# One PSUM bank's causal masks by one matmul with a zero stride over the heads, written ahead of all scores of the step

## What was changed

`max_pass` writes the masks of half of its heads, which is one PSUM bank of 512 columns, with a single matmul: the mask is the moving operand with a zero stride over the heads, and the output is a view of the bank that takes the last 128 columns of each head. That is one matmul for two heads of 256 columns, or for four heads of 128. The scores of that bank follow. `scores` writes the masks of the first bank (first 128 of 256 columns of both heads) and those of the second (both heads of 128 columns) with one matmul each, ahead of its four score matmuls. Waits and signals are as they were.

```diff
--- before.py
+++ after.py
@@ -512,11 +512,14 @@
                 if s == 0 and g == 0:
                     pe.wait_ge(*stacked.at(it, STACK_DMAS * 16 * (a + 1)))
                 qt, heads, n = (1, range(4 * g, 4 * g + 4), S) if g < 4 else (0, range(8 * (g - 4), 8 * (g - 3)), P)
+                half = len(heads) // 2
+                q0 = s * S + qt * P
                 for j, h in enumerate(heads):
-                    q0 = s * S + qt * P
-
-                    mm(dst[:, (j + 1) * n - P:(j + 1) * n], identb[:, :], mask_qk[:, :],
-                       start=True, stop=False, skip_group_check=True)
+
+                    if j % half == 0:
+                        bank = dst[:, j * n:(j + half) * n].rearrange("p (h k) -> p h k", k=n)
+                        mm(bank[:, :, n - P:n], identb[:, :], mask_qk[:, :].unsqueeze(1).to_broadcast([P, half, P]),
+                           start=True, stop=False, skip_group_check=True)
                     last = mm(dst[:, j * n:(j + 1) * n], qs[0:KS, h, q0:q0 + P], ks[0:KS, h, s * S:s * S + n],
                               start=False, stop=True, skip_group_check=True)
                 last.then_inc(sc.sem_full(use), 1)
@@ -538,17 +541,18 @@
                 pe.wait_ge(*sc.emptied(it, use))
                 if g == 0:
                     pe.wait_ge(*max_in[s].at(it, 16 * (a + 1)))
+                masks = mask_kq[:, :].unsqueeze(1).to_broadcast([P, 2, P])
+                early, late = (dst[:, lo:lo + 2 * n].rearrange("p (h q) -> p h q", q=n) for lo, n in ((0, S), (2 * S, P)))
+                mm(early[:, :, 0:P], identb[:, :], masks, start=True, stop=False, skip_group_check=True)
+                mm(late, identb[:, :], masks, start=True, stop=False, skip_group_check=True)
                 for j in range(2):
                     h, s0 = 2 * g + j, s * S
-                    mm(dst[:, j * S:j * S + P], identb[:, :], mask_kq[:, :],
-                       start=True, stop=False, skip_group_check=True)
-                    mm(dst[:, j * S:(j + 1) * S], ks[0:KM, h, s0:s0 + P], qs[0:KM, h, s0:s0 + S],
+                    mm(early[:, j, :], ks[0:KM, h, s0:s0 + P], qs[0:KM, h, s0:s0 + S],
                        start=False, stop=True, skip_group_check=True)
                 for j in range(2):
                     h, s0 = 2 * g + j, s * S + P
-                    cols = dst[:, 2 * S + j * P:2 * S + (j + 1) * P]
-                    mm(cols, identb[:, :], mask_kq[:, :], start=True, stop=False)
-                    last = mm(cols, ks[0:KM, h, s0:s0 + P], qs[0:KM, h, s0:s0 + P], start=False, stop=True)
+                    last = mm(late[:, j, :], ks[0:KM, h, s0:s0 + P], qs[0:KM, h, s0:s0 + P],
+                              start=False, stop=True, skip_group_check=True)
                 last.then_inc(sc.sem_full(use), 1)
 
             def values(it, a, s, g):
```

## The computation

```python
score = jnp.einsum('bhqd,bhkd->bhqk', q, k) / math.sqrt(HEAD_DIM)
causal = jnp.tril(jnp.ones((S, S), dtype=bool))
score = jnp.where(causal[None, None], score, -jnp.inf)
attn = jax.nn.softmax(score, axis=-1)
out = jnp.einsum('bhqk,bhkd->bhqd', attn, v)
```

## Baseline

| | us |
|---|---|
| median of 3 runs | 5034.05 (5032.19 to 5034.44) |
| profiled execution, its own time | 5032.79 |
| its span in the trace | 5031.0 |
| TensorE matmul busy, 23040 matmuls | 3834.2 (76%) |
| TensorE weight load busy, 23040 loads | 2502.7 (50%) |
| VectorE busy | 3439.6 (68%) |
| ScalarE busy | 2091.8 (42%) |
| granted TensorE clock, mean | 0.833 of full |

### Profiler output for the unedited kernel

One profiled execution on the slowest core, in us unless ns is written; L12 is line 12 of the kernel. 1 busy time (PEld: TensorE's weight loads), 2 busy tenths in 40 slices (PEclk: granted clock), 3 DMA queues, 4 the chain that ended last, 5 costly groups with the idle time before them and its releaser, 6 DMA issues.

```text
span 5031.0 us, 67750 instructions
## 1 busy us (share of the span) xinstructions
PE 3834.2 (76%) x23040; PEld 2502.7 (50%) x23040; DVE 3439.6 (68%) x5985; ACT 2091.8 (42%) x3715; POOL 599.1 (12%) x452
## 2 busy tenths in 40 slices
PE   3587778787787887778777787877778877787866
PEld 2354546455463554536455463554536545464534
DVE  2267686776868667686676867667686676867767
ACT  0243444533345343354433445343453533445343
POOL 0001102011020100202011020110202011020101
PEclk7788888887888888888888888878888888888888
DMA  4111110112121021220112211021210212211100
GB/s 90 29 32 29 31 31 17 23 25 34 29 32 29 4 34 29 32 31 7 29 30 32 31 28 23 14 34 29 32 31 4 32 29 32 31 19 21 23 2 3
DMA packets 82081, 135.90 MB, mean 27 GB/s; under 512 B 14202, under 2 KB 75794, under 8 KB 76946
## 3 DMA queue, kind: packets, MB, share of 16 engines
q1 hardware_dynamic: 81684, 130.87, 16.3%
HBM read 87.83 MB, written 42.99 MB: 26 GB/s over the span
## 4 chain that ended last, share of the span: by engine, by line
PE 52%; DVE 20%; issue 18%; ACT 6%; POOL 2%; DMA 1%; SPq 1%; DVEq 0%; POOLq 0%; ACTq 0%
PE ps_bc L705 8%; PE ps_am L570 5%; PE ps_bb L751 5%; DVE sb_hst L1141 5%; PE ps_sc L520 3%; DVE sb_mx L973 2%; PE ps_bc L727 2%; PE ps_sc L518 2%; PE ps_bc L729 2%; PE ps_bc L728 2%; PE ps_sc L545 2%; PE ps_am L572 2%; PE ps_bb L681 2%; DVE sb_dbu L1167 2%; DVE sb_hst L1150 2%
## 5 line engine op out<-in xcount | busy, mean ns | idle before, releaser
L705 PE MATMUL ps_bc<-sb_hst,sb_ident 128*128 128x512 f32 x1024 | 608.6, 725 | 243.7 <-DVE sb_hst L1150 243.7
L1141 DVE TENSOR_TENSOR_SCAN sb_hst<-sb_da,sb_dbu 128x1024 f32<-128x1024 f32 x256 | 598.3, 2337 | 5.0 <-ACT sb_da L1508 2.9
L973 DVE TENSOR_REDUCE sb_mx<-ps_sc 128x4 f32<-128x1024 f32 (+1 forms) x384 | 459.3, 1220 | 194.3 <-PE ps_sc L520 191.7
L518 PE MATMUL ps_sc<-sb_mask_qk,sb_identb 128*128 128x128 bf16 x2048 | 408.4, 260 | 195.9 <-DVE sb_mx L973 109.9
L1410 ACT ACTIVATE sb_tmp<-ps_sc 128x768 f32<-128x768 f32 x512 | 411.6, 811 | 310.7 <-PE ps_sc L551 305.5
L1657 POOL TENSOR_TENSOR sb_nb_acc<-sb_nb_acc,sb_brow 128x512 f32<-128x512 f32 x256 | 335.2, 1309 | 1241.2 <-ACT sb_brow L1542 1241.2
L705 PEld LDWEIGHTS ps_bc<-sb_hst,sb_ident 128*128 128x128 f32 x1024 | 208.9, 220 | 482.9 <-DVE sb_hst L1150 323.6
L520 PE MATMUL ps_sc<-sb_ks,sb_qs 72*128 72x256 bf16 (+1 forms) x2048 | 422.6, 296 | 0.0
L751 PE MATMUL ps_bb<-sb_down,sb_hst 128*128 128x128 f32 x2048 | 306.0, 295 | 119.0 <-DVE sb_hst L1233 106.3
L1508 ACT ACTIVATE sb_da<-sb_dt,sb_decay 128x510 f32<-128x510 f32 x512 | 338.8, 712 | 113.3 <-DVE sb_hst L1141 113.1
L518 PEld LDWEIGHTS ps_sc<-sb_mask_qk,sb_identb 128*128 128x128 bf16 x2048 | 242.9, 120 | 274.6 <-DVE sb_mx L973 146.0
(11 more groups left out here) (220 smaller groups left out, 7546.1 us busy)
## 6 DMA issues: line engine op xcount, KB each, us to landing
part_scratch<-sb_parts SPq DMA_DIRECT2D x288, 128.0 KB, 2.4
sb_qs<-part_scratch SPq DMA_DIRECT2D x128, 256.0 KB
sb_ks<-part_scratch SPq DMA_DIRECT2D x128, 256.0 KB
sb_xin<-in_x SPq DMA_DIRECT2D x16, 256.0 KB, 3.0
sb_qs<-part_scratch SPq DMA_DIRECT2D x32, 128.0 KB
sb_ks<-part_scratch SPq DMA_DIRECT2D x32, 128.0 KB
out_y<-sb_nb_acc SPq DMA_DIRECT2D x16, 256.0 KB, 2.4
sb_da<-in_w SPq DMA_DIRECT2D x1, 1024.0 KB
```

The source lines that it names most:

```text
L518: mm(dst[:, (j + 1) * n - P:(j + 1) * n], identb[:, :], mask_qk[:, :], start=True, stop=False, skip_group_check=True)
L705: last = mm(bc.buf("y")[:, d * T:(d + 1) * T], ident[:, :], hsr.buf(use)[:, j * T:(j + 1) * T], start=False, stop=(g == NCH - 1 and j == 1))
L973: V.tensor_reduce(mx[:, 2 * s + qt, h0:h0 + 2 * T // n], sc.buf(use).rearrange("p (h k) -> p h k", k=n), AX.X, ALU.max, negate=True).then_ ...
L1141: V.tensor_tensor_scan(hsr.buf(use), dar.buf(use), dbr.buf(use), 0.0, ALU.mult, ALU.add)\
```

## On the chip

Faster: a run takes 0.98% less time than it did.

The changed kernel takes 4985.01 us (median of 4 runs, 4980.98 to 4987.3) against 5034.24 us before: a ratio of 0.9902, 95% interval 0.989 to 0.9915. It is 49 us faster, where no change was forecast, with 5024 to 5041 us as the range.

The account below looks back on a forecast made before the run. In max passes TensorE often waits for VectorE; in attend steps TensorE itself is busy and on the chain. Removed matmuls free about nothing (perhaps 3 us on the path), so no change was forecast: 5032 us, range 5024 to 5041.

Parts of the forecast that it names:

- Removed matmuls free almost no time, since the columns stay.: Max passes and attend steps: 2304 of 23040 matmuls go but no column, loads and issue are hidden, so about nothing is freed.
- the allowance of 3 ns a matmul: Room left by starts read to 10 ns: 2304 x 3 ns = 7 us over all, perhaps 3 us on the path.
- A zero stride could run at half rate, 5130 us.: Merged masks' columns cost twice, L518's chain share adds 100 us: 5130 us; slower by over 0.2% had chance 0.11.
- No wait moves and a column costs the same, so the time stands.: Max passes and attend steps: waits stay, a step's last score ends where it did if columns cost the same; no change.

## Review

### Why the prediction was wrong

No change was forecast, 5032 us, and the kernel took 4985.0 us. The main cause of the 49 us is TensorE's granted clock. A pass over a pair of sequences fell from 303.8 to 300.4 us, and 3.09 of these 3.42 us lie in one stretch at the end of the state-space scans, where the last group of four sums took 1.98 instead of 3.78 us and the output projection 2.05 instead of 3.39 us, both unchanged by the diff. The granted clock of that stretch was 0.99 of full after and 0.65 before. That the clock there has this price, and that no saved work is needed for it, is shown: in the kernel before with sixteen extra mask matmuls a pass, put into the 2.70 us wait ahead of that place, the group took 1.98 us and the projection 2.05 us in every pass, and the time was 4964.5 us against 5033.3. That a small shift of the work ahead of it is enough is shown too: with one mask matmul of 0.11 us more in each pass of the changed kernel the group took 3.78 us again.

*Removed matmuls free almost no time, since the columns stay.* Right, and the allowance of 3 ns a matmul (7 us over all, 3 us on the path) was too. At full clock a whole attend step went from 0.674 to 0.653 us. With only the order changed and all 23040 matmuls kept it took 0.659 us, so 0.015 us is order, which the prediction did not have, and 0.006 us for two matmuls is merging, 3 ns each. In a pass 0.13 us was won in the first attention and 0.29 us in the second. The first was no gain at all: the scans behind it started as much earlier and lost it at half clock, in a group of 3.60 instead of 3.44 us. What stayed is 0.29 us, or 4.6 us over sixteen pairs.

*A zero stride could run at half rate, 5130 us.* It did not: two heads' masks of 256 columns start 0.12 us before what follows at full clock (2580.87 to 2580.99 us), and 256 columns of scores take 0.11 us (two such matmuls from 2581.10 to 2581.32 us).

*No wait moves and a column costs the same, so the time stands.* This is the step that failed. The waits did stay (112.4 us for VectorE in the max passes, 109.9 before), and so did the busy time of the other engines. But the same columns did not cost the same in other parts of the pass: the sum held TensorE's clock for fixed and put its term at nothing without a reason. It was 3.09 us a pass at the end of the scans. The page before had the warning: a granted clock of 0.833 on average is a third of the span at half speed (2 x (1 - 0.833) = 0.33). TensorE stood on the chain for 52% of the span, and the costliest line, the sums of 128x512 f32, took 725 ns a matmul on average, between two prices: a group of four takes 1.98 us at full clock and 3.78 us at half. A kernel that falls to half clock and back many times in each pass has more at stake in when the clock turns than in a few nanoseconds of issue.

*The range, 5024 to 5041 us.* It could hold no other clock pattern. One such pattern is 3.4 us a pass away, some 50 us over the run, and the kernel before seems close to it: one of its own runs took 5017.5 us at a mean clock of 0.839.

What the gain is not: it does not go with the matmuls removed. Masks merged in the max passes alone (1280 matmuls fewer) gave 4989.2 us, in the attend steps alone (1024 fewer) 4998.8 us, which together would be 78 us; masks put ahead of the scores with no matmul removed gave 4985.4 us. In these kernels the 3.4 us a pass appear mostly in one of two places. Either the clock stays at full at the end of the scans, as in the changed kernel, or it falls there as before and rises earlier behind them, so that the second router takes 1.02 instead of 1.83 us, and once more ahead of the next pair's projections; the kernel with the new order alone, the changed kernel with 0.11 us of masks added in a pass, and nine of thirteen passes of the one with the max passes alone are of the second kind, and their passes are 300.4 us too. Four passes of the last one have the clock's turns elsewhere in the scans and take about the same. The changed kernel and the one with 0.11 us more in it took 4985.0 and 4986.3 us by different ways. The length of a pass does not follow the work smoothly: 300.4 us and 303.8 us come back in kernel after kernel, and 296.8 us in passes of the kernel with the filled wait. With 0.22 us of masks added to each pass of the kernel before there are passes of 303.8 and 306.9 us and a time of 5048.2 us, 14 us more for 3.5 us of work. Those of 303.8 us are not free either: they lose 3 us at a third place, where the second attention's input projection takes 3.78 instead of 1.98 us, and in most of them an earlier rise of the clock at the second router and ahead of the next pair's projections wins it back.

How little decides it can be read from the traces. With the wait of 2.70 us unfilled, the group behind it starts 5.33 to 5.37 us after the clock's last rise in the changed kernel, where the clock stays up, and 5.49 to 5.50 us in the kernel before, where it falls. The kernel with the attend steps alone has both: 5.35 to 5.38 us in the passes in which the clock stays up, 5.42 to 5.51 us in those in which it falls. At 5.38 us both are seen in the kernel before with 0.22 us of masks added. With the wait filled it stays up at 5.43 to 5.53 us too.

The Trainium skill, page "TensorE: Matmul & The Clock Gate", section "The HAM clock gate", says that the activity watch behind the clock runs freely and does not start anew with the kernel. The traces agree in so far as a shift of the work against the clock's last rise by 0.15 us, from 5.49 to 5.34 us, was enough to have the same wait and the same matmuls met by a full clock once and by a half clock the other time. The section also puts the ramp penalty below 1% of a typical kernel's span. That is said of the clock's warm-up at a kernel's first matmuls; in this loop, which is at half clock for a third of its span, one turn more or less in each pass was worth 1% by itself.

What stays open: why so small a shift decides it just there, and why the other turns of the clock fall where they do. The passes repeat with a scatter of a few hundredths of a microsecond in the changed kernel, so it is no chance of a run, but no run here isolated which earlier matmul decides it. Nor is it shown why the order of masks and scores saves 0.015 us a step, nor which early difference let the kernel with the merged max passes alone, whose attend steps are as before, find the faster pattern.

### What to carry to other kernels

If the mean granted clock is well below 1 and TensorE is on the chain, look at unchanged groups of matmuls at the same place of each pass before and after: a shorter mean there points at the clock, and the granted clock of that stretch tells. A change that touches TensorE's timing in such a loop should be forecast with a wide range, in steps of what one turn of the clock is worth a pass, and judged by the same edit done in halves; if the halves do not add up, the gain belongs to a pattern and the next edit can lose it again. Filling a wait of TensorE with idle matmuls just ahead of work on the chain is a tool of its own: 0.9 us of them a pass gained 69 us here, some 50 of them at the place they were meant for and the rest, unplanned, at a later one.

### What had not been expected of the hardware

- The loop settles on a few lengths: 300.34 to 300.39 us for each settled pass of the changed kernel and 303.74 to 303.83 us of the kernel before, while the kernel with the attend steps alone changed went to and fro, mostly between 300.4 and 303.7 us.
- Work added to TensorE may not show in the time: 0.11 us a pass on top of the changed kernel left the pass at 300.37 us, since the clock took 3 us at one place and gave them back at another.
- The order of matmuls in a bank matters a little with equal columns: a step of 1280 columns took 0.674 us with masks and scores in turns and 0.659 us with the masks first.
